# Layer norm in two pipelined steps, first blocks by tiles, output projection woven into the last attention units

**Profiler page.** How to read it: one execution, slowest core, us unless ns; L and a number is a source line. 1 busy time by engine, 2 the same in 40 slices (tenths; PEclk the granted TensorE clock), 3 DMA queues, 4 the chain that set the end, 5 groups by cost and what they waited for, 6 DMA issues and landing times.

```text
span 3119.2 us, 43216 instructions; the slowest of 8 cores (3108.7 to 3119.2 us)
## 1 busy us (share of the span) xinstructions
PE 2973.5 (95%) x16928; PEld 1525.7 (49%) x16928; DVE 1098.2 (35%) x2137; ACT 606.8 (19%) x1316; POOL 213.1 (7%) x349
## 2 busy tenths in 40 slices
PE   3889999999995899999999999999999999999998
PEld 1465666676563444444444444444444444444443
DVE  3534555555555455321221221111322222321224
ACT  2543444444444111110001000000111111100000
POOL 0000000000000000000000000001000000012220
PEclk9899999999996999999999999999999999999999
DMA  6233223321202544444434443667655555449442
GB/s 179 83 53 70 52 54 70 63 39 32 52 11 66 177 159 145 102 73 77 81 69 80 81 82 56 103 105 128 174 123 112 118 122 110 95 98 199 79 80 112
DMA packets 93944, 293.55 MB, mean 94 GB/s; under 512 B 9008, under 2 KB 33840, under 8 KB 82480
## 3 DMA queue, kind: packets, MB, share of 16 engines
q0 software_dynamic: 46224, 172.05, 32.3%
q1 hardware_dynamic: 46368, 117.98, 10.7%
q10 hardware_dynamic: 1152, 0.75, 0.1%
HBM read 412.45 MB, written 50.33 MB: 148 GB/s over the span
## 4 chain that ended last, share of the span: by engine, by line
PE 91%; DMA 4%; ACT 2%; issue 1%; DVE 1%; POOL 0%; ACTq 0%; DVEq 0%; POOLq 0%; SPq 0%
PE pb L696 39%; PE pb L743 18%; PE pb L316 14%; PE pb L646 7%; PE pb L348 7%; PE pb L449 2%; PE pb L430 2%; DMA sutt<-suv 1%; PE pb L396 1%; ACT xnfmt L292 1%; DMA wdt<-wd 1%; DMA aobt<-aosp 1%; PE pb L621 1%; PE pb L370 0%; DMA wut<-wu 0%
## 5 line engine op out<-in xcount | busy, mean ns | idle before, releaser
L696 PE MATMUL pb<-xn2t,wgt 128*128 128x512 bf16 x2816 | 636.5, 379 | 1.4 <-DVE wut L583 1.4
L696 PE MATMUL pb<-xn2t,wut 128*128 128x512 bf16 x2816 | 636.5, 379 | 0.0
L316 PE MATMUL pb<-xnfmt,wqkt 128*128 128x512 bf16 x2048 | 529.9, 384 | 6.3 <-ACT qbt L324 3.3
L743 PE MATMUL pb<-wdt,hmidt 128*128 128x512 bf16 x2048 | 446.0, 380 | 5.5 <-DVE wdt L583 4.3
L710 DVE SCALAR_TENSOR_TENSOR hmidt<-pb,sutt,silt 128x512 bf16<-128x512 f32 x176 | 132.0, 751 | 893.5 <-PE pb L696 890.7
L696 PEld LDWEIGHTS pb<-xn2t,wgt 128*128 128x128 bf16 x2816 | 274.8, 98 | 334.2 <-issue 1.9
L696 PEld LDWEIGHTS pb<-xn2t,wut 128*128 128x128 bf16 x2816 | 275.1, 98 | 332.7
L706 ACT ACTIVATE silt<-pb,sgtt 128x512 f32<-128x512 f32 x176 | 120.0, 687 | 1292.8 <-PE pb L696 1292.7
L743 PEld LDWEIGHTS pb<-wdt,hmidt 128*128 128x128 bf16 x2048 | 200.2, 98 | 249.5 <-issue 9.1
L348 PE MATMUL pb<-wvt,xnfmt 128*128 128x256 bf16 x2048 | 258.6, 272 | 2.1 <-DMA wvt<-wv 1.6
L646 PE MATMUL pb<-woTt,aobt 128*128 128x512 bf16 x1024 | 225.9, 382 | 27.9 <-DMA aobt<-aosp 27.9
(11 more groups left out here) (72 smaller groups left out, 1869.8 us busy)
## 6 DMA issues: line engine op xcount, KB each, us to landing
wgt<-wg POOLq DMA_DIRECT2D x88, 512.0 KB, 5.2
wut<-wu POOLq DMA_DIRECT2D x88, 512.0 KB, 7.1
wdt<-wd POOLq DMA_DIRECT2D x64, 512.0 KB, 6.5
xt<-x SPq DMA_DIRECT2D x16, 1024.0 KB, 6.8
v1t<-x SPq DMA_DIRECT2D x16, 1024.0 KB, 5.0
r2sp<-v1t SPq DMA_DIRECT2D x16, 1024.0 KB, 3.8
wdx<-wd POOLq DMA_DIRECT2D x24, 512.0 KB, 6.1
wqkt<-wk POOLq DMA_DIRECT2D x16, 512.0 KB, 5.6
```

The costliest lines, as they stand in the source:

```text
L316: t1 = op("pe", lambda e, dc=dc: e.matmul(pb[bank][:, :], w[:, dc * 128:(dc + 1) * 128], xnfm[:, dc * T + b * 512:dc * T + (b + 1) * 512], ...
L696: ins = e.matmul(pb[bank][:, :], w[gu][:, dc * 128:(dc + 1) * 128], xn2[p][:, dc * 1024 + tc * 512:dc * 1024 + tc * 512 + 512], start=(dc ...
L743: ins = e.matmul(pb[ti][:, :], hmid[:, hb * 1024 + ti * 128:hb * 1024 + (ti + 1) * 128], wdt[k % nwd(p)][:, j * 512:(j + 1) * 512], start= ...
```

**Old kernel.**

| | before |
|---|---|
| median of three runs | 3122.1 us |
| the profiled execution, its own time | 3120.8 us |
| its span on the slowest core (core 2) | 3119.2 us |
| spans of the 8 cores | 3108.7 to 3119.2 us |
| TensorE busy | 2973.5 us (95%) |
| VectorE busy | 1098.2 us (35%) |
| ScalarE busy | 606.8 us (19%) |
| mean granted TensorE clock | 0.980 |

**Task.**

```python
def attn(x):                       # one sequence, D = 2048
    xn = (x - mean(x)) * rsqrt(var(x) + eps) * ln_scale + ln_bias
    xg = concat([global_tokens, xn])           # 16 + 2048 tokens
    Q, K, V = xg @ Wq.T, xg @ Wk.T, xg @ Wv.T  # 16 heads of 128
    s = Q @ K.T * scale + sparse_mask          # window of 256, global tokens
    out = softmax(s) @ V
    return out[16:] @ Wo.T + x

def ffn(x):                        # hidden size 5632
    gate = silu(x @ ((wq_gate - 128) * s_gate).T)
    up = x @ ((wq_up - 128) * s_up).T
    return (gate * up) @ ((wq_down - 128) * s_down).T

x = layernorm(x + attn(x))
x = layernorm(x + ffn(x))
```

**Patch.**

- The constants are loaded with semaphores of their own, so that the first transpose waits for the identity alone; the gate and up scales are loaded after the output projection.
- The weights of heads 0 and 1 are issued after the third and the seventh tile of x have landed.
- The statistics of tile t+1 are issued on VectorE before the normalisation of tile t. Block 0 is transposed tile by tile, later tiles in pairs; there the move out of PSUM is shared by ScalarE and VectorE, and from tile 8 the transposes are woven between projection matmuls.
- The main loop takes heads' units from one list, four or five to each block of projections, so that at the end four units are left instead of 16. The matmuls of the first output-projection tile are drawn between these last units.
- The attention output has four buffers instead of three and its loads are issued at different points, the first one before the last block of projections; gate and up weights are loaded at tiles 4, 7 and 10 of the output projection; its transposes are issued in two halves.

```diff
@@ -189,10 +189,11 @@
     xn2 = [at("xn2t%d" % p, ND * 1024, BF16, X2 + 32 * KB * p) for p in range(2)]
     hmid = at("hmidt", NHB * 1024, BF16, HM)
     woT = at("woTt", 4 * ND * 512, BF16, HM)
-    aob = [at("aobt%d" % i, NH * 256, BF16, HM + 64 * KB + 8 * KB * i) for i in range(3)]
+    aob = [at("aobt%d" % i, NH * 256, BF16, o) for i, o in enumerate(
+        (HM + 64 * KB, HM + 72 * KB, X2 + 56 * KB, HM + 80 * KB))]
     gut = [(at("wgt%d" % i, D, BF16, GU + 8 * KB * i),
             at("wut%d" % i, D, BF16, GU + 8 * KB * i + 4 * KB)) for i in range(3)]
-    n2t = [at("n2t%d" % i, D, BF16, GU + 16 * KB + 4 * KB * i) for i in range(2)]
+    n2t = [at("n2t%d" % i, D, BF16, SD + 4 * KB * i) for i in range(2)]
     wdt = [at("wdt%d" % i, D, BF16, WD + 4 * KB * i) for i in range(4)]
     wdt += [at("wdx%d" % i, D, BF16, GU + 4 * KB * i) for i in range(6)]
     v1t = [at("v1t%d" % i, D, F32, WD + 8 * KB * i) for i in range(2)]
...
-    for dst, src in [(ident, id_in), (lnw, lnw_in), (lnb, lnb_in), (mask, mk_in), (sgt, sg_in),
-                     (sut, su_in)]:
-        t_const = dma("act", s_c, dst[:, :], src[:, :])
+    t_id = dma("act", s_c[0], ident[:, :], id_in[:, :])
+    dma("act", s_c[1], lnw[:, :], lnw_in[:, :])
+    t_ln = dma("act", s_c[1], lnb[:, :], lnb_in[:, :])
+    t_mask = dma("act", s_c[2], mask[:, :], mk_in[:, :])
     t_eps = op("dve", lambda e: e.memset(epsv[:, :], EPS))
...
-    load_wqk(0)
+    load_wqk(0, t_x1[2])
     load_wv(0)
-    load_wqk(1)
 
     bfree = {}
 
 
-    def ln1_tile(tt):
-        x = xt[tt % 4]
+    t_rstd1 = {}
+
+    def ln1_stats(tt):
         sl = stat_slot(tt % 4)
         for e4 in range(4):
-            t1 = op("dve", lambda e, e4=e4: e.bn_stats(sl["blk"](e4), x[:, e4 * 512:(e4 + 1) * 512]),
-                    t_x1[tt])
-        t2 = rstd_exp_ln(sl, t1)
+            t1 = op("dve", lambda e, e4=e4: e.bn_stats(
+                sl["blk"](e4), xt[tt % 4][:, e4 * 512:(e4 + 1) * 512]), t_x1[tt])
+        t_rstd1[tt] = rstd_exp_ln(sl, t1)
+
+    def ln1_norm(tt):
+        sl = stat_slot(tt % 4)
         t_n1[tt] = op("dve", lambda e: e.tensor_scalar(
-            n1[tt % 8][:, :], x[:, :], sl["mean"], sl["rstd"], ALU.subtract, ALU.mult),
-            t2, t_n1free.get(tt - 8))
+            n1[tt % 8][:, :], xt[tt % 4][:, :], sl["mean"], sl["rstd"], ALU.subtract, ALU.mult),
+            t_rstd1[tt], t_n1free.get(tt - 8))
         if tt + 4 < NT:
             load_x1(tt + 4)
 
 
     t_xn = {}
-    trb = {k: pb[k][:, :].bitcast(BF16) for k in (4, 6, 7)}
-
-    def transpose_block(b):
-        for c in range(ND):
-            k = 6 + c % 2
-
-            def f(e, c=c, k=k):
-                for i in range(4):
-                    ins = e.transpose(trb[k][:, i * 128:(i + 1) * 128],
-                                      n1[(4 * b + i) % 8][:, c * 128:(c + 1) * 128], ident[:, :])
+    trb = {k: pb[k][:, :].bitcast(BF16) for k in (2, 3, 4, 5, 6, 7)}
+
+    def transposed(tiles, banks):
+
+
+        n = len(tiles)
+        per = 4 // n
+        w = n * 128
+        for g in range(ND // per):
+            k, who = banks[g % len(banks)]
+
+            def f(e, g=g, k=k):
+                for m in range(per):
+                    for i, tt in enumerate(tiles):
+                        c = g * per + m
+                        o = (m * n + i) * 128
+                        ins = e.transpose(trb[k][:, o:o + 128],
+                                          n1[tt % 8][:, c * 128:(c + 1) * 128], ident[:, :])
                 return ins
-            t1 = op("pe", f, t_const, t_n1[4 * b + 3], bfree.get(k))
-            bfree[k] = t_xn[b] = op("act", lambda e, c=c, k=k: e.activation(
-                xnfm[:, c * T + b * 512:c * T + (b + 1) * 512], trb[k][:, 0:512], AF.Identity,
-                scale=lnw[:, c:c + 1], bias=lnb[:, c:c + 1]), t1)
-        for i in range(4):
-            t_n1free[4 * b + i] = t1
+            t1 = op("pe", f, t_id, *[t_n1[tt] for tt in tiles], bfree.get(k))
+            for tt in tiles:
+                t_n1free[tt] = t1
+            for m in range(per):
+                c = g * per + m
+                dst = xnfm[:, c * T + tiles[0] * 128:c * T + tiles[0] * 128 + w]
+                src = trb[k][:, m * w:(m + 1) * w]
+                if who == "act":
+                    t2 = op("act", lambda e, c=c, dst=dst, src=src: e.activation(
+                        dst, src, AF.Identity, scale=lnw[:, c:c + 1], bias=lnb[:, c:c + 1]),
+                        t1, t_ln)
+                else:
+                    t2 = op("dve", lambda e, c=c, dst=dst, src=src: e.tensor_scalar(
+                        dst, src, lnw[:, c:c + 1], lnb[:, c:c + 1], ALU.mult, ALU.add), t1, t_ln)
+            bfree[k] = t2
+            t_xn.setdefault(tiles[0] // 4, {})[who] = t2
+            yield 4
...
-        t_wqkfree[(h, 0)] = t1
...
+    def weave(main, side, every):
+        have = 0
+        for w in main:
+            have += w
+            yield w
+            if have >= every:
+                have -= every
+                x = next(side, None)
+                if x is not None:
+                    yield x
+        for x in side:
+            yield x
...
+    lnq = [0]
+    ln1_stats(0)
     for tt in range(4):
-        ln1_tile(tt)
-    for b in range(NB):
-        transpose_block(b)
-        nxt = 4 * (b + 1)
-        if b + 1 < NB:
-            ln1_tile(nxt)
-            ln1_tile(nxt + 1)
-        if b == 0:
-            draw(proj_vg(0), BIG)
-            draw(proj_kg(0), BIG)
-            draw(proj_kg(1), BIG)
-        draw(proj_kq(0, 0, b), BIG)
-        draw(proj_kq(0, 1, b), BIG)
-        if b + 1 < NB:
-            ln1_tile(nxt + 2)
-        for i in range(4):
-            draw(proj_v(0, 4 * b + i, "act"), BIG)
-        if b + 1 < NB:
-            ln1_tile(nxt + 3)
-        st = chain(proj_kq(1, 0, b), proj_kq(1, 1, b))
-        for i in range(4):
-            step((0, 4 * b + i), st, 16)
-        draw(st, BIG)
+        ln1_next()
+        run(transposed([tt], AA))
+    load_wqk(1, t_x1[6])
+    ln1_next()
+    run(proj_kg(0), kq(0, 0))
+    ln1_next()
+    run(proj_vg(0), vt(0, range(0, 2), "act"), transposed([4, 5], AD))
+    ln1_next()
+    run(vt(0, range(2, 4), "act"))
+    ln1_next()
+    run(transposed([6, 7], AD))
+    ln1_next()
+    run(kq(0, 1))
+    ln1_next()
+    st = weave(vt(0, range(4, 8), "act"), transposed([8, 9], AD), 8)
+    run(st)
+    ln1_next()
+    run(proj_kg(1), kq(1, 0))
+    ln1_next()
+    st = weave(kq(1, 1), transposed([10, 11], AD), 8)
+    for t in range(0, 4):
+        step((0, t), st, 16)
+    run(st)
+    ln1_next()
+    st = chain(kq(0, 2), vt(0, range(8, 12), "act"))
+    for t in range(4, 6):
+        step((0, t), st, 16)
+    ln1_next()
+    for t in range(6, 8):
+        step((0, t), st, 16)
+    run(weave(st, transposed([12, 13], AD), 8))
+    ln1_next()
+    ln1_next()
+    st = weave(kq(1, 2), transposed([14, 15], AD), 8)
+    for t in range(8, 12):
+        step((0, t), st, 16)
+    run(st)
+    st = chain(kq(0, 3), vt(0, range(12, 16), "act"), kq(1, 3))
+    draw(st, 96)
+    for t in range(12, 16):
+        step((0, t), st, 24)
+    draw(st, BIG)
...
+    load_wqk(3)
+    AOB = (0, 1, 2, 3, 0, 1, 3, 0)
+    t_aob = {}
+    t_aofree = {}
+    t_x = {}
+    t_r2 = {}
+
+    def load_aob(b):
+        t_aob[b] = dma("sp", s_aob[AOB[b]],
+                       aob[AOB[b]][:, :].rearrange("p (h k) -> p h k", h=NH),
+                       ao_dram[:, :, b * 256:(b + 1) * 256].rearrange("h p k -> p h k"),
+                       *[t_aofree[i] for i in range(b) if AOB[i] == AOB[b]], t_ao[4 * (NH - 1) + b // 2],
+                       (t_proj_done if b else t_wqkfree[(NH - 2, 1)]),
+                       *(t_attn if AOB[b] == 3 else ()))
+
+    def load_x(tt):
+        t_x[tt] = dma("sp", s_xr[tt % 2], v1t[tt % 2][:, :],
+                      x_in[tt * 128:(tt + 1) * 128, :], t_r2.get(tt - 2),
+                      t_wvfree[NH // 2 - 1], t_pv[(NH - 3, NT - 1)])
+
+    order = iter([(h, t) for h in range(1, NH) for t in range(NT)])
+    for h in range(2, NH):
+        j = h // 2
+        for b in range(NB):
+            v = []
+            if h == 2:
+                v = [vt(1, range(4 * b, 4 * b + 4), "dve")]
+            elif h % 2 == 0:
+                v = [vt(j, range(8 + 2 * b, 10 + 2 * b), "dve")]
+            elif j + 1 < NH // 2:
+                v = [vt(j + 1, range(2 * b, 2 * b + 2), "dve")]
+            head = [proj_kg(h)] if b == 0 else []
+            if b == 0:
+                gens = head + [kq(h, b)] + v
+            else:
+                gens = head + v + [kq(h, b)]
+            if h == 2 and b == 0:
+                gens.append(proj_vg(1))
+            if h % 2 == 1 and j + 1 < NH // 2 and b == NB - 1:
+                gens.append(proj_vg(j + 1))
+            weight = 64 + (64 if h == 2 else 32 if v else 0)
             st = chain(*gens)
-            weight = 32 * 8 + (0 if h % 2 == 1 and j + 1 == NH // 2 else 16 * 8)
```

(181 more changed lines are left out.)

**After the run.** New time over old: 0.9708, so faster.

The kernel went from 3122 to 3031 us: the ratio is 0.9708 (95% interval 0.968 to 0.9736), 91 us saved, inside the forecast's range and 19 us short of its 3012 us. The times compared here, 3030.5 and 3031.3 us, are of executions in which no die ran at a lowered clock; the median of all four, 3093.4 us, holds two in which one die did.

A forecast was written before the change was run, and what follows sets the result against it. TensorE was taken to bound the kernel, busy 2973.5 of 3119.2 us. Savings of 30 + 23 + 7 + 50 + 9 = 119 us, less 9 for new waits, gave 110 us saved: 3012 us, range 2990 to 3043.

The forecast's parts named there:

- start, up to the first projection: Kernel start: with the identity alone awaited and tiles transposed as they land, first projection near 36 us, about 30 us saved.
- first blocks: Four first blocks: woven transposes and a shared move out of PSUM save 28 us, less about 5 for new VectorE waits.
- V's weights for the second pair of heads: First stage: the 10 us on V's weights mostly go, another 7 us saved.
- end of attention: 955 to 1019.5 us: twelve units hide among projections, four share the path with the first output tile; 50 us saved.
- output projection: Output projection: 16 waits of 0.59 us for the transposes' buffers go, 9 us saved.
- new waits: Whole kernel: 9 us taken off the summed saving for waits that the denser order brings.
- a block in 29 us instead of 36: First blocks: woven transposes and a shared move out of PSUM bring each block from about 36 us to 29 us.
- the rival cause: First stage: moves out of PSUM through two banks hold it; with fewer statistics, head 2's projections begin 0 to 3 us earlier.
- The way to end slower: TensorE's in-order queue: output matmuls or transposes stall on late loads or VectorE, clock stays low, 3190 us; slower 0.02.

**Why the prediction was right, and where it was short.**

**The main cause.** The change saves 91 us because TensorE's known idle spans were filled or removed in three places, each put back alone on the chip. The end of attention is the largest: with the last 16 units bare again and the first output tile behind them, the kernel took 3064.4 us instead of 3030.9, so moving and weaving them, with the loads issued among them, saves 33.5 us. In that same run TensorE waited 11.6 us for the attention output, against 27.9 us before, some 16 us more for the other changes to the loads. With the loads of x put back late as well that wait was 17.7 us and the kernel took 3070.7 us, so x ahead in the queue accounts for 6 of the 16; the cause of the other 10 stays open. The first stage put back cost 26 us, the output tile's transposes put back in one place 15.6 us. The sum, 33.5 + 16 + 26 + 15.6, is 91 us; the 16 is a difference of two waits, the others are runs.

| term | forecast | found |
|---|---|---|
| start, up to the first projection | 30 | 23 |
| first blocks | 23 | 3.5 (some 6 for the same work) |
| V's weights for the second pair of heads | 7 | 1.6 |
| end of attention | 50 | 48 by milestones, 33.5 + 16 by the runs |
| output projection | 9 | 15 |
| new waits | -9 | counted in the rows above |

That the total came within 19 us owes something to luck. The start, the blocks and V's weights gave 28 us of the 60 forecast; of the 32 us missing, 9 were covered by the allowance for new waits and 6 by the output projection.

**The end of attention was right.** The forecast took the 64 us between the last projection and the first output matmul, charged 0.8 us to each of twelve units that move into the main loop and 4 us to the last four. The main loop took 13 us longer for the twelve units, the last units and the first output tile took 18.9 us together, some 5 us more than the 13.81 us of a tile's matmuls, and the wait that is left for the load is 1.9 us.

**The step that failed: a block in 29 us instead of 36.** The forecast expected the first blocks to shrink by 28 us less 5, as woven transposes and a shared move out of PSUM would take away waits and keep the clock up. TensorE's waits for ScalarE's moves before its transposes did halve (13.6 to 6.8 us from the first projection on), and the clock rose from 0.84 to 0.93, but the stage from the first projection on took 142.2 us after 145.7. In their place came 9.6 us of waits for normalised tiles, 2.8 us for VectorE's moves, and 4.8 us for the softmax (2.9 before). For the same work that is some 6 us instead of 23, and both terms were mis-sized. The 28 us were about 20: some 10 us of TensorE's busy time and 10 us of waits for moves. The forecast counted four blocks, but only three have their transposes behind the first projection (192 of the 256 transposes), and 32 projection matmuls still took 9.9 us twice, at 43.62 and 81.39 us, against 7.07 at 162 us. The 5 us allowed for "new waits on VectorE" were about 14 (9.6 + 2.8 + 1.9).

The cause of the new waits for tiles, the largest of them, is VectorE's order. Each place in the new sequence issues the statistics of the next tile (2.46 us) ahead of the normalisation (1.28 us) of the one that TensorE needs, and behind the moves of the pair before. In VectorE's timeline after, the normalisation of tile 7 (72.32 us) stands behind a move, two statistics and another normalisation, while TensorE's transposes of tiles 6 and 7 waited until 73.85 us:

```profile
64.99 0.73 DVE L317 TENSOR_SCALAR xnfmt<-pb,lnwt,lnbt 128x256 bf16<-128x256 bf16 x2 [1.32 <-PE pb L302]
65.63 2.46 DVE L272 BATCH_NORM_STATS2 smt<-xt 128x6 f32<-128x512 f32 x4
68.20 0.26 DVE L220 BATCH_NORM_AGGREGATE smt<-smt 128x2 f32<-128x24 f32 x1
68.38 1.28 DVE L278 TENSOR_SCALAR n1t<-xt,smt 128x2048 bf16<-128x2048 f32 x1
69.57 2.46 DVE L272 BATCH_NORM_STATS2 smt<-xt 128x6 f32<-128x512 f32 x4
72.14 0.26 DVE L220 BATCH_NORM_AGGREGATE smt<-smt 128x2 f32<-128x24 f32 x1
72.32 1.28 DVE L278 TENSOR_SCALAR n1t<-xt,smt 128x2048 bf16<-128x2048 f32 x1
```

TensorE's timeline on the other side of that wait:

```profile
64.67 4.61 PE L372 MATMUL pb<-wvt,xnfmt 128*128 128x256 bf16 x32
73.85 1.01 PE L302 MATMUL pb<-identt,n1t 128*128 128x128 bf16 x8 [4.57 <-DVE n1t L278]
```

VectorE was not full: it was busy for 80.9 of the 142.2 us, and idle for 5.6 and 3.7 us just before 55.55 and 59.67 us. With the same instructions in another VectorE order, one place earlier from tile 6 on, the waits for normalised tiles fell from 9.6 to 1.1 us, the stage ended 9.6 us earlier and the kernel took 3018.8 us, 12 us less. With three quarters of the statistics left out it ended 13.6 us earlier and took 3015.5 us. In that run the waits of the transposes for moves out of PSUM stayed (7.7 us, 6.8 in the changed kernel), so the two banks of the transposes, the rival cause, are not where these 13.6 us were. Those waits remain a cost: order gives back 9.6 us of the stage, about half of the 17 to 20 us by which the blocks fell short, and no run tried the moves or the clock for the rest. The Trainium skill, page "TensorE: Matmul & The Clock Gate", section "Architectural detail: the array is 16× 32×32, not 1× 128×128", says that the queues of VectorE and ScalarE are strictly first in, first out; the timeline above agrees: the normalisation of tile 7 started at 72.32 us, behind the normalisation of tile 6 and the statistics of tile 8, though ScalarE had finished the last step of tile 7's statistics at 69.14 us.

**The start was mis-sized by 7 us.** The forecast put the first projection at 36 us, bounded by weights that are issued late. TensorE waited for no weights there; its last wait, 1.79 us before 43.62 us, was for a move of ScalarE. ScalarE moved block 0 tile by tile, 16 moves of 128 columns in 5.67 us for a tile, and was busy for 23.70 of the 24.60 us from 19.0 to 43.6 us. With blocks of 512 columns the same 16 chunks take 0.79 us each in the chain of before, 12.6 us for four tiles instead of 22.7 (first line after, second before):

```profile
37.80 5.67 ACT L313 ACTIVATE xnfmt<-pb,lnbt,lnwt 128x128 bf16<-128x128 bf16 x16
...
45.83 0.79 ACT xnfmt L292
```

This rests on the traces; no run changed it alone.

**V's weights were a misreading.** The forecast read a DMA piece of 10.45 us in the chain of waits as if it were a wait, and priced its going at 7 us. The chain gives the piece its whole length, while TensorE worked through most of it; the wait itself was 1.62 us.

**The output projection was worth more.** The forecast counted 16 waits of 0.59 us, 9 us. With the transposes put back in one place the kernel took 15.6 us more. A group of four transposes behind such a wait also runs alone and takes 0.38 us or more, against 0.45 us for eight in a row, so the whole cost was 1.03 us for a tile.

**The way to end slower did not occur.** The forecast feared output matmuls and transposes that stand in TensorE's queue and hold all behind them. At the end of attention they did not: the woven output tile waited 1.9 us for its load, and the clock there was 1.00. In the first stage transposes that waited for tiles did hold it, for 9.6 us, but the clock still rose.

**What to carry to other kernels.**

When work is shared out to an engine with one in-order queue, what counts is what stands ahead of the instruction that the bottleneck waits for, more than the engine's busy share: order that queue by when TensorE needs each result. A unit that needs several engines in turn should be kept out of the end, where nothing hides its latency, and its place filled with matmuls that are ready early. And a piece of the chain of waits is not a wait: read the bottleneck's own idle time before pricing it. When blocks are counted for a saving, count only those that have the work the saving is on.

**What the runs showed of the hardware.**

In these traces narrow moves out of PSUM cost ScalarE more for a column: 16 moves of 128 columns took 5.67 us (0.35 us each), where one move of 512 columns takes 0.79 us in the chain of before. Four transposes alone between two waits occupied TensorE for 0.38 us, and eight in a row for 0.45. The first projection after the start ran 32 matmuls in 9.98 us while the granted clock read 1.00, where 7.07 us is the time at 162 us: pace and granted clock are to be read together.
